# Spreading the tokens' scales over the partitions: by TensorE and ScalarE, or by way of DRAM on SyncE's queue

### What is the reference?

```python
# y = base product + bias + lora, then:
mag = jnp.max(jnp.abs(x), axis=-1, keepdims=True) * CLIP_RATIO
a_s = jnp.where(mag == 0, 1.0, mag / MAX_QINT)
a = jnp.clip(jnp.round(x / a_s), MIN_QINT, MAX_QINT).astype(jnp.int8)
acc = jnp.matmul(a.astype(jnp.int32), weight.T.astype(jnp.int32))
out = acc.astype(jnp.float32) * a_s * weight_scale.T[None, :, :].reshape(1, 1, -1)
...
x = x + out
```

### What was edited?

The transposes and the copies go. SyncE writes the 128 scales of a tile to a row of a DRAM tensor, waits for that write, and reads the row back to all partitions of `as_s`. In SyncE's program the spread of an odd tile comes at the head of the next batch's turn, followed by that of the even tile; the last one comes after the loop. DVE waits for the read instead of ACT's copy, and PE loses its waits on the copies.

```diff
+        scales = nc.dram_tensor("scales", (NT, P), F32, kind="Internal").ap()
...
+            def spread_scale(t):
+                b, j = divmod(t, 2)
+                sp.wait_ge(scale_ready, t + 1)
+                sp.dma_start(scales[t:t + 1, :].rearrange("o n -> n o"), a_scale[:, t:t + 1]).then_inc(scale_out_done, 16)
+                sp.wait_ge(scale_out_done, 16 * (t + 1))
+                wait_from(sp, scaled_ready, 4 * (b - 1))
+                sp.dma_start(as_s[:, b % 2, j, :], scales[t:t + 1, :].to_broadcast([P, P])).then_inc(as_in, 16)
...
             for b in range(NB):
+                if b >= 1:
+                    spread_scale(2 * b - 1)
+                spread_scale(2 * b)
                 if b >= 1:
                     store(b - 1, 0)
...
                     store(b - 1, 1)
                     if b + 2 < NB:
                         load_x(b + 2, 1)
+            spread_scale(NT - 1)
             last = xr[LAST % 3]
...
-            def copy_scale(t):
-                b, j = divmod(t, 2)
-                act.wait_ge(bc_done, t + 1)
-                wait_from(act, scaled_ready, 4 * (b - 1))
-                nc.scalar.copy(as_s[:, b % 2, j, :], pH[:, 2 * P:3 * P]).then_inc(as_copied, 1)
...
-                dve.wait_ge(as_copied, 2 * b + 2)
+                dve.wait_ge(as_in, 16 * (2 * b + 2))
...
-            dve.wait_ge(as_copied, NT - 1)
+            dve.wait_ge(as_in, 16 * (NT - 1))
...
-            dve.wait_ge(as_copied, NT)
+            dve.wait_ge(as_in, 16 * NT)
...
-                wait_from(pe, as_copied, 2 * b - 1)
...
-            def spread_scale(t):
-                pe.wait_ge(scale_ready, t + 1)
-                wait_from(pe, as_copied, t)
-                pe.wait_ge(ht_ready, (t + 1) // 2 + 1 if t + 1 < NT else NB)
-                nc.tensor.transpose(pH[:, 2 * P:3 * P], a_scale[:, t:t + 1].to_broadcast([P, P]), ident[:, :]).then_inc(bc_done, 1)
...
-                if b >= 1:
-                    spread_scale(t - 1)
-                else:
+                if b == 0:
                     turn_q()
...
-                spread_scale(t)
...
-            spread_scale(NT - 1)
```

More of the change, by code:

```diff
@@ L177, in ffn_kernel @@
         quant_ready, abf_ready = sem("quant_ready"), sem("abf_ready")
-        a_turned, bc_done, as_copied = sem("a_turned"), sem("bc_done"), sem("as_copied")
+        a_turned, scale_out_done, as_in = sem("a_turned"), sem("scale_out_done"), sem("as_in")
         w8_done, scaled_ready, out_ready = sem("w8_done"), sem("scaled_ready"), sem("out_ready")
@@ L527, in _ @@
                 t = 2 * b
-                if b >= 1:
-                    copy_scale(t - 1)
                 if b < LAST:
@@ L533, in _ @@
                 turn_a(t)
-                copy_scale(t)
                 if b < LAST:
@@ L543, in _ @@
                 turn_a(t + 1)
-            copy_scale(NT - 1)
         @block.vector
```

### Where does the old version spend its time?

How to read it: one execution, slowest core, us unless ns; L and a number is a source line. 1 busy time by engine, 2 the same in 40 slices (tenths; PEclk the granted TensorE clock), 3 DMA queues, 4 the chain that set the end, 5 groups by cost and what they waited for, 6 DMA issues and landing times.

```text
span 353.9 us, 5420 instructions
## 1 busy us (share of the span) xinstructions
PE 331.7 (94%) x2111; PEld 269.2 (76%) x2111; DVE 146.6 (41%) x316; ACT 74.8 (21%) x158; POOL 106.5 (30%) x104
## 2 busy tenths in 40 slices
PE   7499968949999999999999999999999999999994
PEld 7368435737888888888878887888888888888884
DVE  4231515647361427052614362435334442544154
ACT  1211016350231213021302130213022211211010
POOL 5400020349141208020702170217022602250235
PEclk9878799887999999999999999999999999999999
DMA  7999952600622224331433143314232513040314
GB/s 232 280 317 408 391 190 53 189 0 2 143 36 46 52 98 74 119 89 62 76 119 91 59 79 117 91 61 106 87 91 72 121 59 91 0 113 0 91 30 180
DMA packets 32366, 39.93 MB, mean 113 GB/s; under 512 B 19044, under 2 KB 19300, under 8 KB 32214
## 3 DMA queue, kind: packets, MB, share of 16 engines
q1 hardware_dynamic: 14674, 34.00, 30.3%
q10 hardware_dynamic: 17284, 4.80, 7.3%
q0 software_dynamic: 384, 0.79, 0.8%
HBM read 23.84 MB, written 8.39 MB: 91 GB/s over the span
## 4 chain that ended last, share of the span: by engine, by line
PE 84%; DMA 4%; issue 3%; DVE 3%; SPq 2%; POOL 2%; ACT 1%; POOLq 0%; DVEq 0%; ACTq 0%
PE pY L929 16%; PE pY L931 16%; PE pY L930 16%; PE acc L971 14%; DMA a_raw<-in_A_dram 2%; PE pG L905 2%; PE pG L906 2%; PE pY L949 2%; PE acc L794 2%; PE pY L841 1%; PE acc L929 1%; PE pG L794 1%; PE acc L931 1%; PE acc L930 1%; DMA lora_r<-bb_lo 1%
## 5 line engine op out<-in xcount | busy, mean ns | idle before, releaser
L929 PE MATMUL pY<-wb_hi,x1h 128*128 128x512 f32 x240 | 99.1, 413 | 4.1 <-DVE wb_lo L691 3.6
L931 PE MATMUL pY<-wb_hi,x1h 128*128 128x512 f32 x240 | 95.1, 396 | 0.0
L930 PE MATMUL pY<-wb_lo,x1h 128*128 128x512 f32 x240 | 95.0, 396 | 0.0
L350 POOL TENSOR_TENSOR x1h<-xr,x1h 128x512 fp32r<-128x512 f32 x32 | 40.9, 1296 | 109.8 <-ACT x1h L479 109.8
L357 POOL TENSOR_TENSOR xr<-scaled,xr 128x512 f32<-128x512 f32 x28 | 35.7, 1287 | 100.1 <-DVE scaled L733 100.1
L929 PEld LDWEIGHTS pY<-wb_hi,x1h 128*128 128x128 f32 x240 | 45.9, 191 | 14.9 <-issue 4.2
L931 PEld LDWEIGHTS pY<-wb_hi,x1h 128*128 128x128 f32 x240 | 45.8, 191 | 10.2
L710 DVE TENSOR_REDUCE mag<-pY 128x1 f32<-128x512 f32 x30 | 20.7, 690 | 79.3 <-PE pY L949 79.2
L930 PEld LDWEIGHTS pY<-wb_lo,x1h 128*128 128x128 f32 x240 | 46.0, 192 | 7.8
L971 PE MATMUL acc<-a_t,w_t 128*128 128x256 bf16 x448 | 51.3, 273 | 0.0
L971 PEld LDWEIGHTS acc<-a_t,w_t 128*128 128x128 bf16 x448 | 42.6, 98 | 8.1 <-issue 3.3
(11 more groups left out here) (159 smaller groups left out, 323.3 us busy)
## 6 DMA issues: line engine op xcount, KB each, us to landing
xr<-in_x_dram SPq DMA_DIRECT2D x16, 512.0 KB, 4.0
out_dram<-xr SPq DMA_DIRECT2D x15, 512.0 KB, 3.1
w_t<-in_W_dram SPq DMA_DIRECT2D x8, 512.0 KB, 18.7
wb_raw<-in_Wb_dram SPq DMA_DIRECT2D x8, 512.0 KB, 13.2
xst<-in_x_dram SPq DMA_DIRECT2D x6, 512.0 KB, 14.8
lora_r<-b SPq DMA_DIRECT2D x24, 64.0 KB, 2.3
r<-ub SPq DMA_DIRECT2D x21, 64.0 KB, 2.4
w_raw<-in_W_dram SPq DMA_DIRECT2D x1, 1024.0 KB, 7.7
```

Source lines behind the costliest of these rows:

```text
L350: nc.gpsimd.tensor_tensor(x1h[:, t % 3, ks, 1, :], xr[(t // 2) % 3][:, t % 2, ks, :], x1h[:, t % 3, ks, 0, :].bitcast(F32), ALU.subtract). ...
L929: nc.tensor.matmul(y_bank(t, half)[:, :], hi, wb_hi[:, k, cols], start=(k == 0), stop=False)
L930: nc.tensor.matmul(y_bank(t, half)[:, :], hi, wb_lo[:, k, cols], start=False, stop=False)
L931: nc.tensor.matmul(y_bank(t, half)[:, :], lo, wb_hi[:, k, cols], start=False, stop=False)
```

### How long did it take before?

| | |
|---|---|
| time, median of 3 | 355.92 us (354.32 to 357.0) |
| profiled execution, time | 355.62 us |
| its span | 353.9 us |
| granted TensorE clock, mean | 0.966 |
| PE busy | 331.7 us, 94% of the span |
| DVE busy | 146.6 us, 41% |
| ACT busy | 74.8 us, 21% |
| POOL busy | 106.5 us, 30% |
| share of the chain that ended last | PE 84%, DMA 4%, issue 3%, DVE 3%, SP's queue 2%, POOL 2%, ACT 1% |

### Did it help?

The edit cost 6.5% of the run time.

The changed kernel takes 381.2 us (median of six runs, 374.99 to 386.4) against 355.45 us (353.13 to 357.0): a ratio of 1.0646, 95% interval 1.0588 to 1.0704. The ratio leaves out the longest runs, so it is smaller than the ratio of the medians. The run with the profile is the shortest of the six; its span is 373.3 us, 19.4 more than the 353.9 before, and what follows accounts for these 19.4. What the longer runs lose beyond that no trace shows.

What follows compares the result with a forecast made beforehand. The prediction took TensorE to bound the kernel nearly everywhere, with no slack at the end. Its terms, -1.8 us on PE and +3.3 us in the tail, gave +1.5 us on 355.92: 357.4 us, range 355.0 to 360.5.

Steps and rivals of the forecast that it cites:

- What PE gains (1.8 us for 16 transposes): On PE, between L930 matmuls: each transpose costs 0.11 us, not its own 0.27, so dropping 16 saves 1.8 us.
- That the tail has no slack, and that the last write and read stand there behind a store: Last tile: write lands with the store at 347.8, read at 350.3, delaying DVE's scaling and later work by 3.3 us.
- That what is added to SP's queue in the batches hides: Repeating batches: scales are wanted only many microseconds later, at the next batch's output scaling, so SP's added work costs nothing.
- The strongest way to a slower kernel, near 361 us: Last tile: write and read take 4 to 5 us each, scale arrives near 354; slower by over 1% got 0.23.
- The other alternative, 355.9 us with both landing in 1.9 to 2 us: Last tile: write and read both land in 1.9 to 2 us, time stays at 355.9; within 1% got 0.73.

### Why was the prediction wrong?

**The cause.** The kernel is 6.5% slower because the write of the scales is 128 pieces of 4 bytes that lie side by side in DRAM, and such a write takes 8.6 us to land, with SyncE waiting for it each time. With the same 128 pieces 512 B apart (and the read taken from an input) it landed in 2.7 us and the kernel took 356.99 us; with pieces of 512 B, written and read back, it landed in 2.7 us too, and the kernel took 355.38; with no write, 354.87; before, 355.43. The Trainium skill, "DMA: Bandwidth & Descriptors", Specifications, says that below 512 B the DMA engines read, modify and write. That would fit neighbouring pieces that wait for each other, but the size alone did not decide here: the 4-byte pieces that were apart were as fast as the 512 B ones. What makes neighbouring pieces slow is not shown.

**What PE gains (1.8 us for 16 transposes): right.** It was read from the distance between two matmuls with and without a transpose between them, 0.11 us, and not from the transpose's own 0.27 us. In the kernel whose pieces lie 512 B apart, the stretch of the repeating batches, with 13 of the transposes gone, is 1.6 us shorter than before (224.1 against 225.7), 0.12 us for each.

**That the tail has no slack, and that the last write and read stand there behind a store: right in kind, wrong in size.** The prediction took the write to land with the store ahead of it, 3.1 us after the store's issue, and the read to take 2.4 us, for a delay of 3.3 us (its own numbers add up to 3.2). With pieces 512 B apart DVE waited 4.2 us, with 512 B pieces 3.9: for a write that behaves like other small DMAs the term was nearly right. The real write took 8.2 us by itself and the read behind it 4.5, and DVE waited 11.1. So this term of the sum, 3.3 us, was mis-sized: it measured 11.1. It took the landing time of a store in long pieces for that of a write to DRAM in pieces of 4 bytes, and that of a 64 KB move between SBUF tiles for the read; no row of the kernel before had such a write. With this path for the last tile alone, and the other 15 by PE as before, the kernel took 368.39 us, 13 more than the 355.43 before; the whole change lost roughly 23 (0.0646 times 355.45).

**That what is added to SP's queue in the batches hides: wrong.** In the profiled run the batches were 8.5 us longer than before, and 10.2 longer than the 224.1 us in which PE does the same work without a gap. PE waited 4.2 us for a load of x and 3.9 us for the low-rank (lora) rows that SP moves; of the other 2.1 us about 1.3 come from the granted clock after the longest wait, half of full speed for some 3 us. The prediction compared when a scale is wanted with when it is made. It didn't add up what SP has to do in one batch. Of one turn of SP's program, 35.4 us long, 17.2 were spent waiting for two writes and 10.8 waiting for stores to land, and PE needs only 34.4 us for a batch. Over the 16 writes SP was held for 133.9 us, and its wait for finished outputs shrank from 125.5 to 26.9. The prediction also took each DMA to be independent of its neighbours: that load of x, with a packed write issued 0.7 us behind it, took 9.4 us and landed with the write, where four other loads in the same place took 3.9 to 4.0.

Which of the two did it, the holding of SP or the slow landings around the write, was tested by adding only the packed writes to the kernel before. With SP's wait the kernel took 365.14 us, without it 360.46, but in both the batches were as short as before (225.7 and 225.6 us), and with SP's wait a turn of its program still held 11.1 us of waits for other engines. So neither alone is enough. Only with the reads in between, and DVE waiting for them, did the batches become longer: one turn then held no more than 0.8 us of such waits, its second write took 10.7 us (8.8 in the median without reads), and stores of 512 KB landed in 5.0 us in the median instead of 3.2. In the turn after the late load, GpSimd's late output held SP for 7.4 us more, after DVE had waited 10.5 us for a read. That the loop is closed in this way, by an SP turn longer than PE's, is read from the trace; no run took one part out with the packed write and the read both kept, and why reads and stores land later there is open.

**The strongest way to a slower kernel, near 361 us: right in kind, too small.** It named exactly this write of 128 pieces of 4 bytes and gave it 4 to 5 us. The read did take 4.5, the write 8.2, and the alternative said nothing of the batches. The other alternative, 355.9 us with both landing in 1.9 to 2 us, would by the prediction's own sum be 356.1 to 356.4 us; the three kernels with a fast write or none took 354.87 to 356.99.

### What carries over to other kernels?

A write to DRAM whose pieces are a few bytes each and adjacent must be priced by a measurement of just that, not by the landing time of other small DMAs: laying the same pieces 512 B apart took it from 8.6 to 2.7 us. When a DMA with a wait is added to a queue, sum up all that this queue does in one turn of the loop and compare it with the turn of the engine that bounds the kernel (35.4 against 34.4 us here), and look at the transfers before and behind it, which may land only when it does. A spread that costs TensorE 0.11 us between other matmuls leaves so little to win (1.6 us here) that even the fast forms of the write only broke even, as the tail gave back 4 us.

### What did the runs show of the hardware?

- A DMA of 512 B in 128 adjacent pieces of 4 bytes to DRAM landed in 8.2 to 8.8 us (medians of 8.6, 8.8 and 8.3 in three kernels, 8.2 and 8.5 for single ones in the tail; the single ones of the changed kernel lie between 7.1 and 11.7). In the tail its packets had been moved some 6 us before it landed. The Trainium skill, "DMA: Bandwidth & Descriptors", Anatomy of one DMA, puts most of the fixed time of a DMA issued by GpSimd, about 2 us, into the confirmation of the last byte by the target memory. For this DMA of SyncE the trace agrees with the place of the time; its amount here is three times as much. Whether 64 B between the pieces would already be enough, or how the time grows with their number, wasn't tried.
- It delays others on the same engines and on another queue: stores issued behind it took 6.0 us in place of 2.5, DMA transposes on ACT's queue 5.4 in place of 3.0, even with no wait for the write. The same page of the Trainium skill, Queues, rings and completion order, says that the increment of a semaphore lands only after every earlier write of that DMA engine, across its queues; the stores behind the write, and the other queue, agree with that. A load of x issued 0.7 us ahead of a packed write landed with it, after 9.4 us; so did one read and one store, after 8.7 and 10.1 us, while ten other transfers in such a place landed in 3.1 to 4.8 us. What decides between the two is open.
- A broadcast read of 512 B took 2.8 to 3.5 us (medians) in the three kernels without packed pieces, but in the tail of the changed kernel 4.5 us right after a packed write had landed, with nothing ahead of it pending, and 5.1 with this path for the last tile alone. Why is open.
